# A transformer layer on eight cores: row numbers searched on eight partitions, patches on VectorE, other places for a few small steps

## The diff under test

- The search for the last separator and the first padding token runs over four chunks of 256 tokens, on eight partitions in place of two. The last value of each chunk is spread over all partitions by a product with a diagonal, scanned, and taken into the maximum with the transposed values. The tokens come in two transfers.
- GpSimd sets marks and the identity first; the identity has a semaphore of its own.
- The patches for padding rows move from ScalarE to VectorE, and all patches stand ahead of the weights' scales in VectorE's order. The transfer of the padding and separator rows stands ahead of that of `w_q`'s first half. The products that keep TensorE busy before the first transposes are 18, not 26.
- In slot 12 the job "top" (the largest values that give the scales of the output weights) has its first part at step 0 as before and its second at step 3, not 1; `wp` 0 takes its place.
- The low halves of `w_out`, and the scales just ahead of them, move from step 3 to the end of slots 14 and 15.
- In the last block the residual of the last two row tiles is added by VectorE, not GpSimd, and four pairs in place of two of the fourth tile's output projection stand behind the first transposes.

```diff
@@ -143,11 +143,16 @@
...
-place = sb(pre, "place", [2, T], F32)
-found = sb(pre, "found", [2, T], F32)
-last_found = sb(pre, "last_found", [2, T], F32)
+CHUNKS = KT // 2
+PARTS, SPAN = 2 * CHUNKS, T // CHUNKS
+tok_i = sb(pre, "tok_i", [PARTS, SPAN], I32)
+marks = sb(pre, "marks", [PARTS, 1], F32)
+place = sb(pre, "place", [PARTS, SPAN], F32)
+found = sb(pre, "found", [PARTS, SPAN], F32)
+last_found = sb(pre, "last_found", [PARTS, SPAN], F32)
+last_diag = sb(pre, "last_diag", [PARTS, PARTS], F32)
+carry = sb(pre, "carry", [P, 2, CHUNKS], F32)
+last_T = sb(pre, "last_T", [P, 2, KT], F32)
@@ -218,10 +224,10 @@
-EARLY, MEMSETS, IDENT, MASKS = 5, 8, 9, 13
+EARLY, MEMSETS, MASKS = 6, 7, 11
 NORM_BANK, FBV_BANK = 6, 7
-WARM = (26, 8, 7)
+WARM = (18, 8, 7)
@@ -299,12 +305,12 @@
 with nc.Block() as block:
     @block.sync
     def _(sp):
-        sp.dma_start(tok_i[:, :], tokens.broadcast_to([2, T])).then_inc(tokens_in, 16)
+        sp.dma_start(tok_i[0:CHUNKS, :], tokens.rearrange("a (m j) -> (a m) j", j=SPAN)).then_inc(tokens_in, 16)
         q_cols = w_q.rearrange("(k p) (h n) -> p h k n", p=P, h=2)
         sp.dma_start(wkvd_f[:, :, :], w_kvd.rearrange("(k p) n -> p k n", p=P)).then_inc(w_in[KVD], 16)
         sp.dma_start(wk_f[:, :], w_kvu[:, KEY_COLS]).then_inc(w_in[KEYS], 16)
+        sp.dma_start(pad_sep[:, :, :], table[1:3, :].unsqueeze(0).broadcast_to([P, 2, C])).then_inc(pad_sep_in, 16)
         sp.dma_start(wq_f[:, :, 0:NH * HD // 2], q_cols[:, 0]).then_inc(w_in[Q_FIRST], 16)
-        sp.dma_start(pad_sep[:, :, :], table[1:3, :].unsqueeze(0).broadcast_to([P, 2, C])).then_inc(pad_sep_in, 16)
         for m in range(KT // 2):
             sp.wait_ge(rows_in[m], 16)
@@ -320,10 +326,18 @@
     @block.gpsimd
     def _(pool):
-        pool.iota(place[:, :], [[1, T]], base=1, channel_multiplier=0,
+        pool.memset(marks[:, :], float(SEP_TOKEN)).then_inc(marks_set, 1)
+        pool.memset(ident[:, :], 0.0).then_inc(ident_set, 1)
+
+        pool.iota(place[:, :], [[1, SPAN]], base=1, channel_multiplier=SPAN,
                   allow_small_or_imprecise_dtypes=True).then_inc(early_set, 1)
-        pool.iota(marks[:, :], [[1, 1]], base=SEP_TOKEN, channel_multiplier=PAD_TOKEN - SEP_TOKEN,
-                  allow_small_or_imprecise_dtypes=True).then_inc(early_set, 1)
+        pool.wait_ge(marks_set, 1)
+        pool.affine_select(out=marks[:, :], in_=marks[:, :], compare_op=ALU.is_ge, fill=float(PAD_TOKEN),
+                           base=CHUNKS - 1, pattern=[[1, 1]], channel_multiplier=-1).then_inc(early_set, 1)
+        pool.memset(carry[:, :, :], 0.0).then_inc(early_set, 1)
+        pool.wait_ge(ident_set, 1)
+        pool.affine_select(out=ident[:, :], in_=ident[:, :], compare_op=ALU.not_equal, fill=1.0,
+                           base=0, pattern=[[-1, P]], channel_multiplier=1).then_inc(ident_set, 1)
         pool.iota(place_T[:, :].rearrange("p (m e) -> p m e", e=2), [[2 * P, KT // 2], [1, 2]], base=0,
...
                   allow_small_or_imprecise_dtypes=True).then_inc(early_set, 1)
...
-        pool.wait_ge(consts_set, MEMSETS)
-        pool.affine_select(out=ident[:, :], in_=ident[:, :], compare_op=ALU.not_equal, fill=1.0,
-                           base=0, pattern=[[-1, P]], channel_multiplier=1).then_inc(consts_set, 1)
...
@@ -383,18 +394,30 @@
...
-        dve.wait_ge(tokens_in, 16)
+        dve.wait_ge(tokens_in, 32)
         then(dve.scalar_tensor_tensor(found[:, :], tok_i[:, :], marks[:, 0:1], place[:, :],
                                       ALU.is_equal, ALU.mult))
         dve.tensor_tensor_scan(last_found[:, :], found[:, :], found[:, :], 0.0, ALU.max,
                                ALU.max).then_inc(found_ready, 1)
+        dve.wait_ge(ident_set, 2)
+        dve.wait_ge(found_ready, 1)
+        dve.tensor_scalar(last_diag[:, :], ident[0:PARTS, 0:PARTS], last_found[:, SPAN - 1:SPAN], None,
+                          ALU.mult).then_inc(lasts_ready, 1)
         dve.wait_ge(start_in, 16)
         dve.tensor_scalar(place_T[:, :], place_T[:, :], start_b[:, 0:1], 2.0, ALU.max, ALU.add)
         dve.tensor_scalar(start_next[:, :], start_b[:, :], 1.0, None, ALU.add)
         dve.tensor_scalar(alive_row[:, :], col[:, :], start_b[:, 0:1], None, ALU.is_ge)
         then(dve.tensor_scalar(alive_col[:, :], part_no[:, :], start_b[:, 0:1], None, ALU.is_ge))
         dve.wait_ge(posT_ready, 1)
-        sep_T, pad_T = (ps[:, 0, n:2 * KT:2] for n in range(2))
+        for kind in range(2):
+            ends = ps[:, 0, 2 * KT + CHUNKS * kind:2 * KT + CHUNKS * (kind + 1) - 1]
+            ins = dve.tensor_tensor_scan(carry[:, kind, 1:CHUNKS], ends, carry[:, kind, 1:CHUNKS], 0.0,
+                                           ALU.max, ALU.max)
+        then(ins)
+        then(dve.tensor_tensor(last_T[:, :, :].rearrange("p k (m e) -> p e k m", e=2),
+                               ps[:, 0, 0:2 * KT].rearrange("p (e k m) -> p e k m", e=2, k=2),
+                               carry[:, :, :].unsqueeze(1).broadcast_to([P, 2, 2, CHUNKS]), ALU.max))
+        sep_T, pad_T = (last_T[:, n, :] for n in range(2))
         then(dve.scalar_tensor_tensor(back[:, :], sep_T, start_next[:, 0:1], place_T[:, :],
                                       ALU.max, ALU.subtract))
         then(dve.scalar_tensor_tensor(back[:, :], pad_T, 0.0, back[:, :], ALU.is_equal, ALU.mult))
@@ -404,11 +427,14 @@
         follows, is_pad, is_sep = (odd_kind[:, n, :] for n in range(3))
...
-        dve.tensor_scalar(is_sep, back_odd, -1.0, None, ALU.is_equal).then_inc(kinds_ready, 1)
...
-            dve.wait_ge(pads_placed, KT // 2)
+        def patches():
+            dve.wait_ge(pad_sep_in, 16)
+            for m in range(KT // 2):
+                ins = dve.tensor_scalar(patch[:, m, :], pad_sep[:, 0, :], is_pad[:, m:m + 1], None, ALU.mult)
+            then(ins)
             for m in range(KT // 2):
                 ins = dve.scalar_tensor_tensor(patch[:, m, :], pad_sep[:, 1, :], is_sep[:, m:m + 1],
                                                patch[:, m, :], ALU.mult, ALU.add)
...
+        patches()
         weight_scales(dve, then, 0)
-        separators()
         weight_low(dve, KVD)
         statistics(0)
         norm_scales(0)
@@ -481,6 +507,8 @@
     @block.scalar
     def _(act):
+        act.dma_start(tok_i[CHUNKS:PARTS, :],
+                      tokens.rearrange("a (m j) -> (a m) j", j=SPAN)).then_inc(tokens_in, 16)
@@ -493,11 +521,6 @@
         for m in range(VALUES):
             square_sum(act, squares, m)
         norm_roots(act, 0, NORM_BANK)
-        act.wait_ge(kinds_ready, 1)
-        act.wait_ge(pad_sep_in, 16)
-        for m in range(KT // 2):
-            act.activation(patch[:, m, :], pad_sep[:, 0, :], ACT.Copy,
-                           scale=odd_kind[:, 1, m:m + 1]).then_inc(pads_placed, 1)
@@ -549,13 +572,15 @@
     @block.tensor
     def _(pe):
-        pe.wait_ge(consts_set, IDENT)
+        pe.wait_ge(ident_set, 2)
+        pe.wait_ge(consts_set, 1)
         pe.wait_ge(found_ready, 1)
-        for t in range(KT):
-            first = 2 * P * (t // 2) + t % 2
-            ins = pe.transpose(ps[:, 0, 2 * t:2 * t + 2], last_found[:, first:first + 2 * P - 1:2],
-                               ident[0:2, 0:2])
-        ins.then_inc(posT_ready, 1)
+        for odd in range(2):
+            pe.transpose(ps[:, 0, PARTS * odd:PARTS * (odd + 1)], last_found[:, odd:SPAN:2],
+                         ident[0:PARTS, 0:PARTS])
+        pe.wait_ge(lasts_ready, 1)
+        pe.matmul(ps[:, 0, 2 * KT:2 * KT + PARTS], ones[0:PARTS, :], last_diag[:, :],
@@ -712,7 +737,7 @@
 FIRST_FREE = 2 * NP - 4
-WEIGHTS_AT = {FIRST_FREE: [("top", 0, 0), ("wp", 0, 0), ("wp", 1, 0)],
+WEIGHTS_AT = {FIRST_FREE: [("wp", 0, 0), ("top", 0, 0), ("wp", 1, 0)],
               FIRST_FREE + 1: [("wp", 2, 0), ("wp", 3, 0)],
@@ -1189,6 +1214,12 @@
...
+
+        def out_weights_low(s):
             if s == WO_SPLIT_AT[0]:
                 late_scales()
             if s in WO_SPLIT_AT:
@@ -1197,10 +1228,6 @@
                 dve.wait_ge(wo_hi, n + 1)
                 dve.scalar_tensor_tensor(wo_s[:, 1, half, :], wo_f[:, half, :], inverse[:, 0:1],
                                          wo_s[:, 0, half, :], ALU.mult, ALU.subtract).then_inc(wo_lo, 1)
...
@@ -1244,6 +1271,7 @@
                         prob_low(s, n)
             if STEPS // 2 - 1 < len(jobs):
                 job_low(jobs[STEPS // 2 - 1])
+            out_weights_low(s)
     @block.tensor
     def _(pe):
@@ -1434,7 +1462,9 @@
             for st in range(STEPS):
                 if st < len(scores) and scores[st]:
                     score_step(*scores[st])
-                if st // 2 < len(jobs):
+                if st == 0 and ("top", 0, 0) in jobs:
+                    job_part(("top", 0, 0), 0)
+                if st // 2 < len(jobs) and (jobs[st // 2], st % 2) != (("top", 0, 0), 0):
                     job_part(jobs[st // 2], st % 2)
                 if is_head(s + 2) and st < NM:
```

(61 more changed lines are left out.)

## What the kernel has to compute

```python
sep_j = where(tokens == SEP_ID, j, 0)
pos = where(valid, j - running_max(sep_j) + 2, 1)      # valid until the first PAD
h = table[pos]                                         # 1024 x 256
x = layernorm(h)
kv = (x @ w_kv_down) @ w_kv_up                         # rank 128, 16 heads of 64
q = x @ w_q
h = h + softmax(causal(q @ k.T / 8)) @ v @ w_out
x = layernorm(h)
r = relu(ternary(w_fc) @ x * scale + gate * (x @ v.T @ fast_b.T @ u.T))
h = h + ternary(w_proj) @ (r * r) * scale              # hidden width 1024
```

## Baseline

| what | value |
|---|---|
| time, median of 3 runs | 211.86 us (208.13 to 214.22) |
| the profiled execution's own time | 210.45 us |
| its span on the slowest core (core 3) | 208.6 us |
| spans of the eight cores | 201.3 to 208.6 us |
| TensorE clock granted, by core | 0.966 to 0.983 of full speed |
| busy, TensorE matmul | 176.5 us (85%) |
| busy, VectorE | 155.1 us (74%) |
| busy, ScalarE | 124.9 us (60%) |
| busy, GpSimd | 125.4 us (60%) |

### One profiled run, no edit

How to read it: one execution, slowest core, us unless ns; L and a number is a source line. 1 busy time by engine, 2 the same in 40 slices (tenths; PEclk the granted TensorE clock), 3 DMA queues, 4 the chain that set the end, 5 groups by cost and what they waited for, 6 DMA issues and landing times. The chain is left out here.

```text
span 208.6 us, 5487 instructions; the slowest of 8 cores (201.3 to 208.6 us)
## 1 busy us (share of the span) xinstructions
PE 176.5 (85%) x2097; PEld 131.7 (63%) x2097; DVE 155.1 (74%) x402; ACT 124.9 (60%) x226; POOL 125.4 (60%) x170
## 2 busy tenths in 40 slices
PE   0209958878699899999999999997899899999982
PEld 0109944423357578678667677775788698877861
DVE  5408975469678978899879969968767983669872
ACT  2048257573377667666777767668399773248660
POOL 8840039699358768968999786777488952000005
PEclk9999996999889999999999999999699999999999
DMA  0885440065665779513532434353200000000002
GB/s 18 145 256 126 141 101 3 0 145 116 156 189 153 221 151 275 133 39 78 113 77 50 105 77 89 69 116 69 47 0 3 0 5 3 0 5 0 0 3 101
DMA packets 14542, 17.64 MB, mean 85 GB/s; under 512 B 3618, under 2 KB 10034, under 8 KB 14516
## 3 DMA queue, kind: packets, MB, share of 16 engines
q1 hardware_dynamic: 13604, 16.22, 32.1%
q0 software_dynamic: 320, 1.05, 2.0%
q10 hardware_dynamic: 592, 0.02, 0.2%
HBM read 6.78 MB, written 0.52 MB: 35 GB/s over the span
## 5 line engine op out<-in xcount | busy, mean ns | idle before, releaser
L924 POOL TENSOR_TENSOR prob_lo<-prob 128x448 f16<-128x448 f32 (+1 forms) x77 | 74.2, 975 | 28.4 <-ACT prob L1019 28.1
L1019 ACT ACTIVATE prob<-ps,coef 128x448 f32<-128x448 f32 (+1 forms) x80 | 58.6, 734 | 32.9 <-PE ps L1274 32.4
L1321 PE MATMUL ps<-v_lo,prob 128*128 128x64 f16 x320 | 39.0, 194 | 0.0
L1320 PE MATMUL ps<-v_hi,prob 128*128 128x65 f16 x320 | 39.0, 195 | 0.0
L1321 PEld LDWEIGHTS ps<-v_lo,prob 128*128 128x128 bf16 x320 | 29.3, 99 | 7.2 <-issue 0.3
L1269 PE MATMUL ps<-q,k 128*128 128x512 f16 (+7 forms) x128 | 33.7, 292 | 0.1
L1323 PE MATMUL ps<-v_hi,prob_lo 128*128 128x65 f16 x256 | 33.3, 194 | 0.0
L1320 PEld LDWEIGHTS ps<-v_hi,prob 128*128 128x128 bf16 x320 | 30.8, 99 | 3.7
L1274 PE MATMUL ps<-q,k 65*128 65x448 f16 (+6 forms) x112 | 29.6, 277 | 0.0
L1291 PE MATMUL ps<-k,q 128*128 128x512 f16 (+1 forms) x84 | 27.6, 356 | 2.1 <-DMA q<-q_pair 2.1
L1121 DVE TENSOR_REDUCE part_max<-ps 128x1 f32<-128x512 f32 x32 | 21.9, 686 | 6.4 <-PE ps L1291 6.4
(11 more groups left out here) (227 smaller groups left out, 421.1 us busy)
## 6 DMA issues: line engine op xcount, KB each, us to landing
k<-k_pair SPq DMA_DIRECT2D x48, 128.0 KB, 2.3
q<-q_pair SPq DMA_DIRECT2D x48, 64.0 KB, 2.0
wq_f<-L_attn_w_q SPq DMA_DIRECT2D x2, 512.0 KB, 5.5
wpr_f<-L_ffn_w_proj SPq DMA_DIRECT2D x1, 1024.0 KB, 5.4
wfc_f<-L_ffn_w_fc SPq DMA_DIRECT2D x1, 1024.0 KB, 5.8
wo_f<-L_attn_w_out SPq DMA_DIRECT2D x1, 1024.0 KB, 7.0
wk_f<-L_attn_w_kv_up SPq DMA_DIRECT2D x1, 512.0 KB, 10.0
wfc_f<-L_attn_w_kv_up SPq DMA_DIRECT2D x1, 512.0 KB, 3.9
```

What stands on the lines that cost most here:

```text
L924: pool.tensor_tensor(prob_lo[:, h % 2, span], prob[:, h % 2, span], prob[:, h % 2, :].bitcast(BF16)[:, 2 * span.start + 1:2 * span.stop:2] ...
L1019: act.activation(prob[:, h % 2, g_at[g]:g_at[g] + g_width[g]], ps[:, S_BANK + n % 2, 0:g_width[g]], ACT.Exp, bias=coef[:, BIAS:BIAS + 1], ...
L1320: pe.matmul(dst, p_hi, v_hi[:, par, kt, a, :], start=(kt == 0), stop=False)
L1321: pe.matmul(dst[:, 0:HD], p_hi, v_lo[:, par, kt, a, :], start=False, stop=False)
```

## Expected

It took a chain of weight landing, scales, patches and statistics to bound the prologue, and TensorE the heads. Gains of 0.5 + 1.4 + 0.2 + 0.3 + 0.1 = 2.5 us off 211.86 gave 209.4 us, range 206.4 to 212.0.

## Measured

The edit saved 1.1% of the run time.

| | before | after |
|---|---|---|
| median of 42 runs each | 210.39 us | 208.53 us |
| ratio, after to before | | 0.9888, 95% interval 0.9858 to 0.9917 |
| profiled execution: time, span of the slowest core | 210.45, 208.6 us | 210.98, 209.2 us |
| TensorE busy on that core | 176.5 us (85%) | 174.3 us (83%) |

The change makes the kernel faster by 1.1%, about 2.4 us of 210.4. Some executions of every kernel here take over 1.5% longer than its fastest, the profiled one of after among them: ratios and mean spans in this text leave them out, and of that profile the span is not compared, only the stages.

A forecast was written before the change was run, and what follows sets the result against it.

The forecast's parts named there:

- The standstill in the heads: Heads: TensorE's 1.8 us wait for VectorE's diagonal mostly goes, as the job's parts stand three steps apart; 1.4 us gained.
- The prologue: Start of the kernel: shorter scan and moved patches, set against a later third weight matrix; net gain about 0.5 us.
- The row numbers: Prologue: scan over 256 columns, about 0.6 us and not 2.28, so the first gather issues some 2 us before 8.74.
- The stretch behind the scales: Prologue: taking VectorE's patches off it gives 1.67 us, less about 0.4 waiting for the first weight's high half.
- The third matrix: Prologue: it lands an estimated 0.5 to 1 us later, behind padding and separator rows and with gathers competing earlier.
- the 2.79 us of issue: Prologue: issue time given to the padding and separator rows, which now stand ahead of the third weight matrix.
- Low halves of `w_out` at slots' ends: Heads: moving these low halves to the ends of slots gives a gain of about 0.2 us.
- The end: End of the kernel: last addition moves from GpSimd, 724 ns, to VectorE at about 400; 0.3 us gained.
- the other split of the output products: Output projection: splitting its products differently gives a gain of 0.1 us.
- The way in which it could have been slower: Prologue: third weight matrix over 3 us late, losing more than the heads win, 212.8 us; slower by over 2% given 0.03.

## Review

### Why the prediction was nearly right, and where it was not

The prediction took 2.5 us off 211.86, to 209.4 us, a ratio of 0.988; measured is 0.9888, 0.9858 to 0.9917. The main cause of the measured gain is the second part of the "top" job, the product with the diagonal, which now stands at step 3 of slot 12 (the stretch from the first exponential of head 12 to that of head 13) and not at step 1. TensorE no longer stands still for 1.8 us, and does not run at half clock behind it: the slot takes 7.32 us on all cores in place of 9.56 us on six and 8.41 on two. With this edit alone the kernel took 0.9942 of the time before (0.9888 to 0.9995), and the mean span of a core fell by 1.5 us; with the whole change except this edit, slot 12 was as long as before. That the forecast 2.5 us lie so near to 2.4 is in part luck: one term left out the clock, one had the wrong sign, and two others came out smaller or unproven.

- **The standstill in the heads, 1.4 of 1.8 us forecast, because GpSimd is nearly as loaded.** That most of the wait goes held, but that reason for the rest did not show, and the term is two terms. The standstill itself gave 1.09 us (8.41 to 7.32). It did not give 1.8, because a new wait of 1.0 us came up in front of the job's first part, on all eight cores; about 0.1 us of it lies ahead of the slot, and a wait of 0.26 us for VectorE's maxima, which stood behind the standstill on core 0, is gone too. The code explains what the trace shows: a job may write its PSUM bank once the job two numbers before it has been read; "top" now has the next number, so it waits for the copy of `yT` by ScalarE, of the job just done. That link was read from the trace and the code and not tried by itself.
- **The clock behind it was missed.** The sum has no term for it. Of 24 core records of three kernels with the 1.8 us wait, 15 show a 3.4 us stretch at half clock that begins 0.1 to 1.7 us behind its end, worth 1.15 us. With the old order of jobs and the wait filled by products that nothing reads, none of 8 records shows one, and with the job moved none of 16. 1.09 + 15/24 x 1.15 = 1.8 us for a mean core, and 1.5 was measured (standard error 0.3). Page "TensorE: Matmul & The Clock Gate" of the Trainium skill says, in "What's actually happening", that the clock is gated to half by default and that activity releases it. These traces agree: the granted clock is 1.00 or 0.5, and in slot 12 it stayed at 1.00 where TensorE was kept busy.
- **The prologue, 0.5 us net: not proven.** The row numbers come 1.6 us sooner in the median (forecast about 2), though on five of 24 core records later than on any before, because VectorE waits there for the transfer of `start`, 2.8 to 3.9 us; it is now issued 0.6 us later, and the prediction had no such wait. The stretch behind the scales, 1.67 less 0.4 us in the forecast, is 1.4 us shorter. The third matrix, the first half of `w_q`, forecast to land 0.5 to 1 us later, does so by 0.84 us in the median, but it lands anywhere from 7.7 to 14.9 us before and from 9.0 to 14.7 after, so that size is not shown. Nor is the 2.79 us of issue that the forecast gave the patch rows their cost: in their new place they take 0.43 us on all 24 records, and the matrix is issued 0.5 us later. By slot 5 the medians differ by 0.57 us, within the same spread. With the edits of the prologue alone the kernel took 0.998 of the time before, 0.991 to 1.005, which agrees with 0.5 us and with none at all. Whether the later landing comes from the patch rows ahead in the queue or from the earlier gathers was not separated.
- **Low halves of `w_out` at slots' ends, 0.2 us of gain: wrong in sign.** From the first exponential of slot 13 to that of 14 it is 5.88 us and on to that of 15 it is 4.62 us with and without this edit, and the stretch behind that is 0.15 us longer with it. Before, VectorE waited there 0.7 us for the high halves, and none of TensorE's waits at that place traces back to it, so there was nothing to gain; why 0.15 us is lost stays open.
- **The end, 0.3 us for the last addition on VectorE and 0.1 for the other split of the output products.** Measured 0.26 for both: the addition takes 0.50 us, not about 0.4. The transposes' results are read 0.45 us sooner (4.68 against 5.13 us from the last block's first read of the attention output), but the first activation of the feed-forward only 0.11 us sooner; from the last activation to the end 0.14 is gained.

Put together from mean spans: 1.5 (the job) + 0.2 (prologue) - 0.15 + 0.26 = 1.8 us, against 2.4 by the ratio of the whole change. That ratio comes from other runs, and its interval is 1.7 to 3.0 us in time, so the sum lies inside it. By the same measure as the sum the whole change gives 1.95 us (mean span 202.42 us over 18 runs, standard error 0.13, against the 204.37), so most of the 0.6 us between the two middles may lie in what is measured, the slowest core or the mean of all, and not in a part. The way in which it could have been slower, the third matrix over 3 us late, did not come about in the median: it was 0.84 us late.

### What to carry to other kernels

Price a standstill of the engine that sets the time with what its clock does behind it: look at the granted clock in the stretch after the wait, core by core, not at the wait alone. Where a job is moved to another number of a round of buffers, ask whose buffer it now takes; here that gave back 1.0 of 1.8 us. Where a transfer is put into a queue, look at what stood first there and who needs it: here `start` was issued 0.6 us later, and on five of 24 core records the row numbers that need it came later than on any before. A wait of an engine that is not the bound, like that for the high halves of `w_out`, is no reason to move its work.

### What the runs showed that was not expected

A standstill of 1.8 us was followed by 3.4 us at half clock on 15 of 24 core records, and not on the other 9. The wait is 1.79 or 1.80 us in all of them, in the same work, so its length does not tell them apart; it begins at another moment on each core (137.1 to 144.9 us from the start), and no run moved that alone. What decides stays open.

Of that 1.8 us, 0.7 was a VectorE instruction of 4x4 elements that stood behind GpSimd. Timelines of VectorE and GpSimd, before, core 3:

```profile
145.68 0.94 DVE L1237 TENSOR_SCALAR top_diag<-ident,top_row 4x4 f32<-4x4 f32 x1
```

```profile
145.56 1.04 POOL L924 TENSOR_TENSOR prob_lo<-prob 128x512 f16<-128x512 f32 x1
```

It ends at 146.62, just after GpSimd's subtraction at 146.60. In after it starts at 149.38, when GpSimd's subtraction is all but over (149.44), and takes 0.22 us:

```profile
149.38 0.22 DVE L1264 TENSOR_SCALAR top_diag<-ident,top_row 4x4 f32<-4x4 f32 x1
```

```profile
148.40 1.04 POOL L949 TENSOR_TENSOR prob_lo<-prob 128x512 f16<-128x512 f32 x1
...
149.88 0.93 POOL L949 TENSOR_TENSOR prob_lo<-prob 128x448 f16<-128x448 f32 x1 [0.44 <-ACT prob L1044]
```

The instruction took 0.94 or 0.95 us in all 32 core records with the old order of jobs and 0.22 in all 16 with the new. The other way round, GpSimd's two selections beside VectorE's long scan took 2.66 us before and 0.94 beside the short one. Page "SBUF — State Buffer" of the Trainium skill, in "SBUF: two separate sides", calls the port pair that VectorE and GpSimd share "an exclusive lock, not a bandwidth split"; the 0.94 against 0.22 us agree with that; no run here set the two engines apart in time with all else equal.
